# Expert loop of a four-layer transformer kernel: gate activated in PSUM, shared expert first, weights and routing in smaller portions

## What was changed

- ScalarE writes the activated gate of a weighted pair back to the PSUM bank that it read. VectorE reads it there, weights it, and puts the result in `sw`. TensorE may write the bank again when the weighting is done, where it waited for the activation before. ScalarE no longer waits for its SBUF buffer, but for the shared expert, which keeps one.
- The shared expert comes first in each chunk, at `e == 0`, and the 16 pairs are `e` 1 to 16. `expert(j)` gives the columns of the weights, `weighted_by(j)` the count of weighted pairs.
- The first 4 pairs of the first chunk are loaded one by one, 256 KB each, each with its own semaphore, after the store of the first chunk's weights alone has landed. The stores of chunks 2 and 3 are issued behind them.
- The routing of the second half has its pieces at steps 2 to 48, where it had them at steps 2 to 28; its transposes, copies and stores move from chunk 2 to chunk 3.

```diff
--- before.py
+++ after.py
@@ -1551,6 +1551,8 @@
         (g_ready, u_ready, silu_done, sw_done, h_done, hh_done, hl_done, down_done, f_copied, ft_ready, ft_copied) = (
             sem("p5_" + n) for n in ("g", "u", "silu", "sw", "h", "high", "low", "down", "fc", "ft", "ftc"))
         wb_in = [sem(f"p5_wb{q}") for q in range(WG)]
+        wb_first = [sem(f"p5_wb0_{r}") for r in range(WG)]
+        stored_0 = sem("p5_stored_0")
         stat, var_ready, rooted, shift_ready, shifted, added, stored_out = (sem("p5_" + n) for n in (
             "stat", "var", "rooted", "shift", "shifted", "added", "out"))
         LOG_EXP, ARCTAN = "natural_log_exp_and_others", "sigmoid_and_others"
@@ -1561,6 +1563,14 @@
 
         def within(c):
             return 0 <= c < NC
+
+        def expert(j):
+
+            return (j - 1) % EALL if j % EALL else EP
+
+        def weighted_by(j):
+
+            return j // EALL * EP + j % EALL
 
         @block.tensor
         def _(pe):
@@ -1640,7 +1650,7 @@
                 if j == 0:
                     pe.wait_ge(copied_w, HC)
                 pe.wait_ge(hl_done, j + 1)
-                gated(ps_f[c % 2][:], wd_h, e, hh[:, j % HR, :], hl[:, j % HR, :], start=(e == 0), stop=(e == EP)) \
+                gated(ps_f[c % 2][:], wd_h, expert(j), hh[:, j % HR, :], hl[:, j % HR, :], start=(e == 0), stop=(e == EP)) \
                     .then_inc(down_done, 1)
 
             def turned_f(c):
@@ -1672,21 +1682,23 @@
             for j in range(NJ):
                 c, e = j // EALL, j % EALL
                 high, low = (x_h[:, i, c * CH:(c + 1) * CH] for i in range(2))
-                if j >= 2:
+                if j >= 2 and (j - 2) % EALL:
+                    pe.wait_ge(sw_done, weighted_by(j - 2))
+                elif j >= 2:
                     pe.wait_ge(silu_done, j - 1)
                 elif j == 0:
                     pe.wait_ge(y3_done, NC)
                     pe.wait_ge(low_done, NC)
-                gated(ps_g[j % 2], wg_h, e, high, low).then_inc(g_ready, 1)
+                gated(ps_g[j % 2], wg_h, expert(j), high, low).then_inc(g_ready, 1)
                 if j >= 2:
                     pe.wait_ge(h_done, j - 1)
-                gated(ps_u[j % 2], wu_h, e, high, low).then_inc(u_ready, 1)
+                gated(ps_u[j % 2], wu_h, expert(j), high, low).then_inc(u_ready, 1)
                 if j >= LATE:
                     down(j - LATE)
                 if c and e == 5:
                     turned_f(c - 1)
-                if c == 2 and 4 <= e < 12 and e % 2 == 0:
-                    by_expert(HC + (e - 4) // 2)
+                if c == 3 and e < 8 and e % 2 == 0:
+                    by_expert(HC + e // 2)
             for j in range(NJ - LATE, NJ):
                 down(j)
             turned_f(NC - 1)
@@ -1772,7 +1784,8 @@
             def by_expert(c):
                 act.wait_ge(turned_w, c + 1)
                 if c >= HC:
-                    act.wait_ge(stored_w, 16 * HC)
+                    act.wait_ge(stored_0, 16)
+                    act.wait_ge(stored_w, 16 * (HC - 1))
                 act.copy(wT[:, (c % HC) * CH:(c % HC + 1) * CH], (ps_s[c % 2] if c < HC else ps_l)[0:E, :]) \
                     .then_inc(copied_w, 1)
 
@@ -1848,20 +1861,22 @@
             for j in range(NJ):
                 c, e = j // EALL, j % EALL
                 act.wait_ge(g_ready, j + 1)
-                if j >= 2:
-                    act.wait_ge(sw_done, (j - 2) // EALL * EP + min((j - 2) % EALL + 1, EP))
-                    act.wait_ge(h_done, j - 1)
-                act.activation(silu[:, j % 2, :], ps_g[j % 2], ACT.Silu, scale=g_scale[:]).then_inc(silu_done, 1)
+                if e:
+                    act.activation(ps_g[j % 2], ps_g[j % 2], ACT.Silu, scale=g_scale[:]).then_inc(silu_done, 1)
+                else:
+                    if c:
+                        act.wait_ge(h_done, j - EALL + 1)
+                    act.activation(silu[:, 0, :], ps_g[j % 2], ACT.Silu, scale=g_scale[:]).then_inc(silu_done, 1)
                 if j:
                     hidden_high(j - 1)
                 if c and e == 4:
                     finished(c - 1)
                 if c and e == 7:
                     keep(c - 1)
-                if c == 2 and 5 <= e < 13 and e % 2 == 1:
-                    by_expert(HC + (e - 5) // 2)
-                if c == 2 and 6 <= e < 14 and e % 2 == 0:
-                    store_weights(HC + (e - 6) // 2)
+                if c == 3 and e < 9 and e % 2 == 1:
+                    by_expert(HC + e // 2)
+                if c == 3 and 2 <= e < 10 and e % 2 == 0:
+                    store_weights(HC + (e - 2) // 2)
             hidden_high(NJ - 1)
             finished(NC - 1)
             keep(NC - 1)
@@ -2090,17 +2105,19 @@
             for j in range(NJ):
                 c, e = j // EALL, j % EALL
                 dve.wait_ge(silu_done, j + 1)
-                if e < EP:
-                    if e % WG == 0:
-                        dve.wait_ge(wb_in[e // WG], 32 * (c + 1))
-                    dve.tensor_tensor(sw[:, j % 2, :], silu[:, j % 2, :], wb[:, e // WG, e % WG, :], ALU.mult) \
-                        .then_inc(sw_done, 1)
-                    dve.wait_ge(sw_done, c * EP + e + 1)
+                if e:
+                    q, r = (e - 1) // WG, (e - 1) % WG
+                    if j < WG + 1:
+                        dve.wait_ge(wb_first[r], 32)
+                    elif r == 0:
+                        dve.wait_ge(wb_in[q], 32 * (c if q == 0 else c + 1))
+                    dve.tensor_tensor(sw[:, j % 2, :], ps_g[j % 2], wb[:, q, r, :], ALU.mult).then_inc(sw_done, 1)
+                    dve.wait_ge(sw_done, weighted_by(j))
                 dve.wait_ge(u_ready, j + 1)
                 if j >= HR:
                     dve.wait_ge(hl_done, j - HR + 1)
                 dve.scalar_tensor_tensor(hT[:, j % HR, :], ps_u[j % 2], h_scale[:],
-                                         (sw if e < EP else silu)[:, j % 2, :], ALU.mult, ALU.mult).then_inc(h_done, 1)
+                                         sw[:, j % 2, :] if e else silu[:, 0, :], ALU.mult, ALU.mult).then_inc(h_done, 1)
                 if j == 2:
                     choices(1)
                 if j == 4:
@@ -2109,19 +2126,19 @@
                     others()
                 if j == 8:
                     group_sums()
-                if 10 <= j < 10 + NG:
-                    group_rank(j - 10)
-                if j == 15:
+                if 10 <= j < 18 and j % 2 == 0:
+                    group_rank((j - 10) // 2)
+                if j == 18:
                     masked()
-                if 16 <= j < 20:
-                    best(4 * (j - 16), 4)
-                if 21 <= j < 25:
-                    marked(4 * (j - 21), 4)
-                if j == 26:
+                if 20 <= j < 24:
+                    best(4 * (j - 20), 4)
+                if 34 <= j < 42 and j % 2 == 0:
+                    marked(2 * (j - 34), 4)
+                if j == 42:
                     kept(1)
-                if j == 27:
+                if j == 46:
                     totals(1)
-                if j == 28:
+                if j == 48:
                     shares(1)
                 if c and e == 9:
                     statistics(c - 1)
@@ -2228,23 +2245,36 @@
 
         @block.sync
         def _(sp):
-            for c in range(HC):
+            def store(c, landed):
                 sp.wait_ge(copied_w, c + 1)
-                sp.dma_start(w_dram[:, c * CH:(c + 1) * CH], wT[:, c * CH:(c + 1) * CH]).then_inc(stored_w, 16)
+                sp.dma_start(w_dram[:, c * CH:(c + 1) * CH], wT[:, c * CH:(c + 1) * CH]).then_inc(landed, 16)
+
+            def spread_pairs(c, q, r, n, landed):
+                for i in range(2):
+                    first = 2 * (WG * q + r) + i
+                    sp.dma_start(wb[64 * i:64 * (i + 1), q, r:r + n, :],
+                                 w_dram[first:first + 2 * n - 1:2, c * CH:(c + 1) * CH].partition_broadcast(64)) \
+                        .then_inc(landed, 16)
+
+            store(0, stored_0)
+            store(1, stored_w)
             sp.wait_ge(x_ready, NC)
+            sp.wait_ge(stored_0, 16)
+            for r in range(WG):
+                spread_pairs(0, 0, r, 1, wb_first[r])
+            for c in range(2, HC):
+                store(c, stored_w)
             for c in range(NC):
-                sp.wait_ge(stored_w, 16 * HC * (c // HC + 1))
+                if c:
+                    sp.wait_ge(stored_w, 16 * (HC * (c // HC + 1) - 1))
                 for q in range(WG):
                     if c:
                         sp.wait_ge(sw_done, (c - 1) * EP + WG * q + WG)
                     if c >= 2 and q == WG - 1:
                         sp.wait_ge(added, CT * (c - 1))
                         sp.dma_start(out[:, tiles(c - 2), :], xs[:, tiles(c - 2), :]).then_inc(stored_out, 16)
-                    for i in range(2):
```

(6 more changed lines are left out.)

## The computation

```python
def _gate(x, gate_w, gate_bias):
    scores = jax.nn.sigmoid(jnp.einsum('th,eh->te', x, gate_w))
    scores_choice = scores + gate_bias[None, :]
    # best 2 of 4 groups of experts by the sum of their two largest scores,
    # in them the best 8 of 32 experts
    ...
    topk_w = topk_w / (topk_w.sum(-1, keepdims=True) + 1e-20) * 2.5
    return (topk_idx, topk_w)

g = jnp.einsum('th,eih->eti', x, expert_gate)          # 32 experts, 64 hidden values each
u = jnp.einsum('th,eih->eti', x, expert_up)
outs = jnp.einsum('eti,ehi->eth', jax.nn.silu(g) * u, expert_down)
final = sum over the chosen experts of outs * topk_w
shared = (silu(x @ shared_gate.T) * (x @ shared_up.T)) @ shared_down.T   # 128 hidden values
return final + shared
```

## Baseline

| | before |
|---|---|
| three runs | 1669.25 to 1671.39 us, median 1670.04 |
| profiled execution | 1672.72 us |
| its span | 1670.9 us, mean granted clock 0.932 |
| TensorE busy | 1396.0 us (84%), 9107 matmuls |
| VectorE busy | 1049.0 us (63%) |
| ScalarE busy | 1330.4 us (80%) |
| GpSimd busy | 493.7 us (30%) |
| moved by DMA | 66.73 MB |

### One profiled run, no edit

The page is one execution under the profiler, slowest core; times in us unless marked ns, Lnnn a source line. Parts: engine busy times, 40 slices in busy tenths (PEclk is TensorE's granted clock), DMA queues, the critical chain, the costliest instruction groups (busy, mean ns, idle before and its releaser), DMA issues. The chain is left out here.

```text
span 1670.9 us, 26341 instructions
## 1 busy us (share of the span) xinstructions
PE 1396.0 (84%) x9107; PEld 501.9 (30%) x9107; DVE 1049.0 (63%) x2143; ACT 1330.4 (80%) x1533; POOL 493.7 (30%) x457
## 2 busy tenths in 40 slices
PE   4489999999999999999999996673564558999996
PEld 3212222222222222222222222452233523444442
DVE  6446464655556476555646463676855759888886
ACT  2489999999999999999999995563599535566664
POOL 6401010010101110010101002584533515666665
PEclk8789999999999999999999997886778769999998
DMA  3402000000000010000000002000000036565450
GB/s 87 133 26 54 19 22 9 24 19 10 20 19 24 6 24 19 11 19 20 22 6 24 19 6 81 1 1 0 1 0 1 1 79 147 117 137 123 117 130 22
DMA packets 75802, 66.73 MB, mean 40 GB/s; under 512 B 38134, under 2 KB 53238, under 8 KB 75286
## 3 DMA queue, kind: packets, MB, share of 16 engines
q1 hardware_dynamic: 74764, 64.52, 15.9%
q10 hardware_dynamic: 912, 0.57, 0.1%
HBM read 53.62 MB, written 9.31 MB: 38 GB/s over the span
## 5 line engine op out<-in xcount | busy, mean ns | idle before, releaser
L861 ACT ACTIVATE prob<-ps_s 128x1024 f32<-128x1024 f32 x992 | 920.9, 1055 | 11.3 <-PE ps_s L781 4.4
L806 PE MATMUL ps_o<-prob,vts 128*32 128x512 f32 x3968 | 545.9, 605 | 18.4 <-DVE vec_prob L941 17.4
L781 PE MATMUL ps_s<-qts,kts 64*128 64x512 bf16 x2048 | 343.9, 385 | 25.0 <-ACT prob L861 15.1
L1045 POOL TENSOR_TENSOR ors<-ovar,minus_half 128x4 f32<-128x4 f32 x64 | 92.6, 1447 | 841.9 <-DVE ovar L905 834.4
L781 PEld LDWEIGHTS ps_s<-qts,kts 64*128 64x128 bf16 x2048 | 78.7, 93 | 419.4 <-ACT prob L861 286.4
L2221 POOL TENSOR_TENSOR d_all<-s_sb,d_all 128x512 f16<-128x512 f32 x136 | 165.1, 1216 | 128.8 <-ACT d_all L1787 128.8
L1854 ACT ACTIVATE s_sb<-py_w,g_scale 128x512 f32<-128x512 f32 x136 | 93.2, 686 | 59.3 <-PE py_w L1634 58.3
L806 PEld LDWEIGHTS ps_o<-prob,vts 128*32 128x32 f32 x3968 | 81.1, 108 | 185.0 <-issue 185.0
L1787 ACT CAST d_all<-s_sb 128x512 f16<-128x512 f32 x136 | 83.4, 613 | 63.0 <-DVE s_sb L2102 61.9
L2096 DVE TENSOR_TENSOR s_sb<-s_sb,d_all 128x512 f32<-128x512 f32 x128 | 99.5, 777 | 40.4 <-ACT s_sb L1854 23.5
L936 DVE SCALAR_TENSOR_TENSOR series<-series,rest 128x1024 f32<-128x1024 f32 x96 | 117.1, 1220 | 1.2
(11 more groups left out here) (309 smaller groups left out, 2018.9 us busy)
## 6 DMA issues: line engine op xcount, KB each, us to landing
d_all<-w_by_expert SPq DMA_DIRECT2D x64, 512.0 KB, 8.0
q_by_part<-q_parts SPq DMA_DIRECT2D x8, 384.0 KB, 2.9
k_by_part<-k_parts SPq DMA_DIRECT2D x8, 384.0 KB, 3.0
kts<-k_by_part SPq DMA_DIRECT2D x32, 96.0 KB
qts<-q_by_part SPq DMA_DIRECT2D x64, 48.0 KB
xs<-in_x SPq DMA_DIRECT2D x8, 256.0 KB, 6.6
kts<-k_by_part SPq DMA_DIRECT2D x32, 64.0 KB
qts<-q_by_part SPq DMA_DIRECT2D x64, 32.0 KB
```

Of the source, the lines that this page charges most:

```text
L781: last = pe.matmul(ps_s[:, 2 * buf + i, :], kts[rows, hp, kt * P:(kt + 1) * P], qts[rows, qp, r * 512:(r + 1) * 512], start=True, stop=True)
L806: mm = pe.matmul(ps_o[VW * j:VW * (j + 1), r, :], vts[:, hp, kt, :], weights, start=(kp == 0), stop=(kp == KP - 1))
L861: act.activation(prob[:, m % RING, :, :].rearrange("p a n -> p (a n)"), ps_s[:, 2 * (n % BUFS):2 * (n % BUFS) + 2, :].rearrange("p a n -> ...
L1045: pool.tensor_tensor(ors[:], ovar[:], minus_half[:], ALU.pow).then_inc(ors_ready, 1)
```

## Expected

The prediction took TensorE to bound the steady loop, with the first weights and then VectorE's routing limiting the opening. Gains of 9 and 7 us less 2 and 0.7 made about 13 us: 1656.5 us, range 1649 to 1664.

## Timing with the edit

The edit saved 1.1% of the run time.

The changed kernel took 1655.06 us (median of four runs, 1649.64 to 1656.22), the kernel before 1670.39 us (four runs). The medians differ by 15.3 us, a quotient of 0.9908. The ratio on record is 0.9885 with a 95% interval of 0.9864 to 0.9905, which would be about 19 us of 1670 (16 to 23). The two do not say quite the same; both say faster, by some 15 to 20 us. The profiled execution took 1656.22 us with a span of 1654.5 us and a mean granted clock of 0.930.

A forecast was written before the change was run, and what follows sets the result against it.

The forecast's parts named there:

- The stall of about 9 us for the first weights: Opening of the expert loop: TensorE's standstill until the first full megabyte lands would go, gaining 9 us.
- 7 us would come back behind the stall: Steps after the stall up to 1450 us: of 12 us lost, half clock's 3 included, 7 would return.
- 2 us for the second megabyte: Opening of the loop: a new wait of about 2 us, since the weights keep the same rate.
- one hidden product that kept 0.75 us: VectorE's operation reading PSUM beside SBUF kept 0.75 us beside a stretched neighbour; weighting from PSUM should do likewise.
- fit into the 0.5 us that VectorE has spare: Routing pieces spread to every second or later step would fit VectorE's spare 0.5 us per step.
- TensorE bounds the steady loop: Steady expert loop: TensorE busy 38.95 of 40 us, about 20 steps per 40 us; no gain entered the sum.
- 0.7 us at the end: End of the loop: a cost of 0.7 us, since the last expert is now a weighted one.
- A longer chain through the PSUM bank: Gate-to-gate chain: 0.2 us more in each of 136 steps would add 27 us, giving 1684 us; slower: chance 0.05.

## Review

### Why the forecast of a faster kernel was right, and where its sum was not

**The main cause.** The kernel went from 1670.39 to 1655.06 us first of all because ScalarE leaves the activated gate in PSUM, where VectorE's weighting (its multiplication of 128x512 activated gates by the routing weights) reads it. With that alone on the kernel before, the time fell from 1672.04 to 1658.53 us and the expert loop from 315.0 to 302.3 us. With that alone taken out of the changed kernel, the time was 1675.60 us and the loop 314.8 us: no gain left. (The loop is taken from its first matmul to the end of the span; it has 136 steps in 8 chunks of 17. Stretches of steps are taken from the start of one hidden product, VectorE's multiplication by up, to that of another.) The mechanism lies in the weighting. With both operands in SBUF it was held up where an operation of GpSimd had begun before it, until 0.55 us after that operation's end: 26 of 128 took over 0.8 us, up to 1.66 us for 0.69 us of work. Where the weighting began first it kept its time and GpSimd's subtraction was lengthened, to 1.68 us at most. With one operand in PSUM no weighting took over 0.69 us, the 20 that began while GpSimd was at work included. The Trainium skill says it in "SBUF — State Buffer", section "Who interferes with whom": a VectorE instruction with two SBUF inputs contends with a GpSimd instruction that reads SBUF, one with at most one SBUF input (outside the two-port modes) does not. By that rule the traces agree: 26 operations over 0.8 us against 0. With ScalarE's old waits put back and the gate still in PSUM, the loop stayed at 294.6 us, so the loosened waits are not the cause.

**The stall of about 9 us for the first weights would go.** Right. The first pair was expected near 1360 us, 4.1 us after the loop's start before, and the first weighting came 4.1 us after the loop's start. The first hidden product came 2.9 us after TensorE's first matmul, where it had been 12.9 us. TensorE's longest wait behind it was 2.8 us, and the full clock came back at 1361.2, some 1.6 us after the loop's start, and stayed. The loads by pairs carry part of this: with the first megabyte in one piece steps 0 to 24 were 3.4 us longer. How the rest is shared between the shared expert, which needs no weights, and the earlier issue of the loads was not measured. But the statement is true only for the opening. With the gate in SBUF the same 10 us were won and then lost again over the loop. Moving the shared expert to the front put a weighted pair beside VectorE's additions at the end of a chunk, and that pair took 1.65 us there: a chunk cost 35.72 us, against 34.95 us before the change. Leaving the gate in PSUM took away this cost of the new order together with the old one.

**7 us would come back behind the stall, from weighting in PSUM and wider routing.** Less came. From the first hidden product to step 35 the time went from 80.5 to 76.3 us, 4.2 us less, where the sum had 7 us less the 2 us for the second megabyte; and steps 35 to 59 took 50.7 us for 48.6, 2.0 us more. The mechanism of the weighting was right: 687 ns on average for 777, and no stretch. The forecast drew it from one hidden product that kept 0.75 us, in a row that does not show GpSimd beside it; the trace of the whole loop before does, since 109 of the 136 hidden products began while GpSimd was at work and none took over 0.75 us. The wider routing was the wrong step. With the routing at its old steps the loop took 294.0 us, 0.9 us less than with the spread. The pieces "fit into the 0.5 us that VectorE has spare" only if they keep their duration. At every second step four small additions of two SBUF operands fell beside GpSimd's subtraction and took 1.00 to 1.21 us, where with the routing at its old steps they took 0.23 us. Those 3.5 us are about the 3.3 us that the spread lost up to step 24, for 2.3 us won from there to step 59; that they are the cause was not tested by itself.

**TensorE bounds the steady loop, so nothing was put down for it.** This was the mis-sized term of the sum, 0 for what measured 7.1 us. A share of 38.95 us in 40 reads as bound by TensorE, but the missing 1.05 us came once in every chunk, behind a weighting of 1.62 us, and with the matmuls around it starting 1.43 us apart instead of 0.21 us it cost 1.2 us; two smaller delays make it about 1.5 us. Without them a chunk takes 33.46 us instead of 34.95, and steps 59 to 131 took 7.1 us less. In those windows the changed kernel has TensorE busy for 34.00 of 34.00 us. This term, left at 0, more than made up for what was missing before step 59.

**Costs of 2 us for the second megabyte and 0.7 us at the end.** The first was right: VectorE waited 2.4 us for the second megabyte, 3.2 us for weights in all. The second was right too, but another gain covers it. From the start of TensorE's last up product to the last hidden product it took 1.47 us in the changed kernel and 0.77 us with the gate in PSUM and the shared expert still last, 0.7 us less. In the kernel before it was 1.72 us, so against that kernel the cost does not show.

**A longer chain through the PSUM bank could bind every step.** It did not. Up to 1480 us TensorE's matmuls waited eight times for a weighting, 7.2 us in all: 2.8 us once, while VectorE itself waited for the second megabyte, and under 0.9 us in each of the others, most of them while VectorE also did the routing. From 1480 us on they did not wait for one at all.

So the total was right, 13 us forecast and 15.3 us between the medians, but it was closer than its terms. The loop alone gained 20.1 us in the profiled executions: 10 us in the opening, 1.1 us lost again up to step 24, 3.3 us won from there to step 59, 7.1 us up to step 131 and 0.9 us behind it. The whole profiled execution gained only 16.4 us, because the layers ahead of the loop, which the change does not touch, took 3.7 us longer; their length differed by up to 9.6 us between profiled executions. That the time came out within 1.5 us of the forecast is in part this chance. With all 20 us in the time it would have been about 1650 us, at the edge of the stated range of 1649 to 1664.

### What to carry to other kernels

A mean of 777 ns where most of the operations take 690 is worth a look at the single operations, since the stretched ones can lie in the one place per chunk where they are on the path. Where VectorE and GpSimd work side by side, count the SBUF operands of VectorE's operations, and look which engine begins first. If ScalarE makes one of them from PSUM, it can leave it in PSUM, provided that the bank may be held longer. A gain in the opening of a loop is only a lead: here a new order of steps won 10 us at the start and paid them back, chunk by chunk, until the operation that it had moved beside another was made immune.

### What was not expected of the hardware

- What is lost goes by how much of GpSimd's operation is left, and not by how much VectorE moves. Adding 128x64 values took 0.23 us alone and 1.00 to 1.21 us beside GpSimd's subtraction of 1.16 us; weighting 128x512 values took 0.69 us alone and up to 1.66 us. A small operation lost as much as a large one, up to 1 us.
- The order decides who loses. The 39 weightings before that took over 0.72 us had all begun after GpSimd's operation, and the 80 that began with GpSimd idle took 0.69 us at most.
- GpSimd loses as well, where VectorE began first: its 136 subtractions averaged 1216 ns before (up to 1678) and 1166 ns after, and its eight powers of 128x4 values 1409 ns before and 1018 ns after (GpSimd's spans in a profile are rough).
- Activating the gate took 686 ns on average from PSUM to SBUF before the change and 661 ns in place in PSUM after it.
